# Loading four row tiles ahead of a weight, and taking each part of the weight for all tiles

### What does this kernel compute?

```python
def attn(x, Wk, Wq, Wv):
    K = x @ Wk;  Q = x @ Wq;  V = x @ Wv
    scores = einsum('bnd,bmd->bnm', Q, K) / sqrt(d)
    scores = where(causal, scores, -inf)
    return softmax(scores) @ V

def ffn(x, weight_q, weight_scale, bias):      # weight_q is int8
    x_scale = max(max(abs(x), -1), EPS) / 127
    x_q = clip(round(x / x_scale), -128, 127)
    return (x_q @ weight_q.T) * x_scale * weight_scale + bias

x = x + attn(layernorm(x), Wk, Wq, Wv)
x = x + ffn(layernorm(x), weight_q, weight_scale, bias)
```

### What does the change do?

The load of Wv waits until the rows of tile 0 have landed, so rows of tiles 0 to 3 are ahead of it. Rows of tiles 4, 5 and 6 are issued when parts 3, 4 and 6 of Wv have landed; before, tiles 4 and 5 followed parts 4 and 6, and tile 6 went out behind tile 5. TensorE transposes tiles 0 and 1 before any values and takes the parts of Wv for more tiles at a time, with 98 idle turns in place of 132. VectorE takes the statistics of tiles 0 and 1 before it normalizes tile 0, and ScalarE copies values of the first four groups together, after the copies of tiles 0 to 3.

```diff
@@ sync_program
             for t in range(NT):
-                if t in (4, 5):
-                    sy.wait_ge(sem[f"d_wv{(4, 6)[t - 4]}"], 16)
+                if NT0 <= t < NT0 + 3:
+                    sy.wait_ge(sem[f"d_wv{(3, 4, 6)[t - NT0]}"], 16)
                 if t >= NX:
                     sy.wait_ge(sem["s_xn"], t - NX + 1)
@@ gpsimd_program
+            wait_x(g, 0)
             for p in range(8):
                 g.dma_start(wvs[:, p * D:(p + 1) * D],
                             wv_h[p * 128:(p + 1) * 128, :]).then_inc(sem[f"d_wv{p}"], 16)
@@ tensor_program
             te.wait_ge(sem["d_ident"], 16)
-            idle_turns(75)
+            idle_turns(68)
             transposes(0)
-            idle_turns(16)
+            idle_turns(4)
+            transposes(1)
+            idle_turns(4)
             first_values(0, 0, (0,))
-            idle_turns(18)
-            first_values(0, 1, (0,))
-            transposes(1)
-            idle_turns(15)
+            idle_turns(8)
             first_values(0, 0, (1,))
-            first_values(0, 1, (1,))
-            idle_turns(8)
+            idle_turns(14)
             transposes(2)
+            first_values(0, 1, (0, 1))
+            first_values(0, 0, (2,))
+            first_values(0, 1, (2,))
             first_values(0, 2, (0, 1))
-            first_values(0, 3, (0, 1))
-            for q in range(4):
-                first_values(0, q, (2,))
             transposes(3)
-            first_values(1, 0, (0, 1, 2))
-            first_values(1, 1, (0, 1, 2))
+            first_values(0, 2, (2,))
+            first_values(0, 3, (0, 1, 2))
             for q in range(4):
                 first_values(0, q, (3,))
-            first_values(1, 0, (3,))
-            first_values(1, 1, (3,))
-            first_values(1, 2, (0, 1, 2, 3))
-            first_values(1, 3, (0, 1))
+            for q in range(3):
+                first_values(1, q, (0, 1, 2, 3))
             transposes(4)
-            first_values(1, 3, (2, 3))
+            first_values(1, 3, (0, 1, 2, 3))
@@ vector_program
-            for t in range(NT):
+            stats(0)
+            stats(1)
+            normalize(0)
+            normalize(1)
+            for t in range(2, NT):
                 stats(t)
@@ scalar_program
-            for t in range(NT0):
-                rstd(t)
-                if t < NT0 - 1:
-                    copy_out(t)
-            copy_values((0, 1))
-            copy_out(NT0 - 1)
-            copy_values((2, 3))
-            rstd(NT0)
-            copy_values((4, 5))
-            copy_out(NT0)
-            rstd(NT0 + 1)
-            copy_values((6, 7))
-            copy_out(NT0 + 1)
+            rstd(0)
+            rstd(1)
+            copy_out(0)
+            copy_out(1)
+            rstd(2)
+            copy_out(2)
+            rstd(3)
+            copy_out(3)
+            copy_values((0, 1, 2, 3))
+            rstd(4)
+            copy_out(4)
+            copy_values((4, 5, 6, 7))
+            rstd(5)
+            copy_out(5)
```

### Where does the old version spend its time?

The page is one execution under the profiler, slowest core; times in us unless marked ns, Lnnn a source line. Parts: engine busy times, 40 slices in busy tenths (PEclk is TensorE's granted clock), DMA queues, the critical chain, the costliest instruction groups (busy, mean ns, idle before and its releaser), DMA issues.

```text
span 347.9 us, 5547 instructions; the slowest of 8 cores (346.2 to 347.9 us)
## 1 busy us (share of the span) xinstructions
PE 330.7 (95%) x1747; PEld 162.4 (47%) x1780; DVE 202.1 (58%) x369; ACT 113.4 (33%) x214; POOL 84.6 (24%) x52
## 2 busy tenths in 40 slices
PE   6788999999999999999999999999999999999784
PEld 6643555554444444444454444444445544444241
DVE  1634777730533333422354578777868878787874
ACT  1444443431000000220374244344454344353530
POOL 5003200001000000000201145543535534345552
PEclk9999999999999999999999999999999999999899
DMA  5999999944300000070232346855545775536134
GB/s 126 229 167 288 239 255 202 170 150 141 102 0 1 2 0 2 0 185 2 56 81 81 46 111 151 201 164 136 141 123 167 175 188 125 155 89 176 32 122 181
DMA packets 44732, 43.16 MB, mean 124 GB/s; under 512 B 34080, under 2 KB 34080, under 8 KB 44704
## 3 DMA queue, kind: packets, MB, share of 16 engines
q1 hardware_dynamic: 40336, 34.41, 36.4%
q0 software_dynamic: 4368, 8.39, 14.0%
HBM read 31.52 MB, written 8.39 MB: 115 GB/s over the span
## 4 chain that ended last, share of the span: by engine, by line
PE 84%; DMA 7%; DVE 4%; issue 3%; ACT 1%; POOL 1%; DVEq 0%; ACTq 0%; SPq 0%; POOLq 0%
PE psF L342 25%; PE psF L452 17%; PE psF L468 16%; PE psBF L481 13%; PE psBF L435 8%; DMA wv_sb<-wv 6%; PE psF L356 3%; PE psBF L326 2%; DMA xbuf<-x 1%; DVE st L632 1%; DVE xq L588 1%; POOL wv_sb L286 1%; DVE st L608 1%; DVE st L529 0%; ACT A_sb L745 0%
## 5 line engine op out<-in xcount | busy, mean ns | idle before, releaser
L301 POOL TENSOR_TENSOR x1b<-x,bb_sb 128x1024 f32<-128x1024 f32 x15 | 35.3, 2351 | 163.5 <-DVE x L600 163.5
L452 PE MATMUL psF<-xnT,QT 128*128 128x512 bf16 (+3 forms) x316 | 61.1, 347 | 0.2
L468 PE MATMUL psF<-Vt,AT_sb 128*128 128x512 bf16 x262 | 60.1, 379 | 0.5
L481 PE MATMUL psBF<-wqt_sb,xqT 128*128 128x512 bf16 x237 | 54.7, 383 | 2.5 <-DVE t L625 2.4
L755 ACT ACTIVATE A_sb<-psF,st 128x1024 bf16<-128x1024 f32 (+7 forms) x24 | 20.6, 859 | 84.4 <-DVE st L569 79.0
L452 PEld LDWEIGHTS psF<-xnT,QT 128*128 128x128 bf16 x320 | 30.2, 98 | 30.5
L342 PE MATMUL psF<-wv_sb,xnT 128*128 128x512 bf16 x187 | 43.0, 379 | 0.8 <-ACT xnT L715 0.5
L468 PEld LDWEIGHTS psF<-Vt,AT_sb 128*128 128x128 bf16 x272 | 26.0, 98 | 29.5 <-issue 0.3
L481 PEld LDWEIGHTS psBF<-wqt_sb,xqT 128*128 128x128 bf16 x240 | 23.5, 98 | 30.9 <-issue 3.3
L308 POOL TENSOR_TENSOR outf<-t,x1b 128x1024 f32<-128x1024 f32 x13 | 30.6, 2354 | 17.1 <-DVE t L625 17.1
L600 DVE SCALAR_TENSOR_TENSOR x<-psF,st,xr 128x512 f32<-128x512 f32 x32 | 23.3, 747 | 18.0 <-PE psF L468 17.8
(11 more groups left out here) (61 smaller groups left out, 301.8 us busy)
## 6 DMA issues: line engine op xcount, KB each, us to landing
xbuf<-x SPq DMA_DIRECT2D x16, 512.0 KB, 8.9
xr<-x SPq DMA_DIRECT2D x16, 512.0 KB, 4.4
y<-outf SPq DMA_DIRECT2D x15, 512.0 KB, 3.3
wv_sb<-wv POOLq DMA_DIRECT2D x8, 256.0 KB, 18.0
wqT_sb<-wqT POOLq DMA_DIRECT2D x4, 512.0 KB, 26.1
wkT_sb<-wkT POOLq DMA_DIRECT2D x4, 512.0 KB, 29.0
wqt_sb<-wqt POOLq DMA_DIRECT2D x1, 2048.0 KB, 10.7
wsb_sb<-wsb SPq DMA_DIRECT2D x1, 512.0 KB, 3.8
```

The costliest lines, as they stand in the source:

```text
L301: g.tensor_add(x1b_of(h)[:], x1[h % 2][:], bb[:]).then_inc(sem["s_x1b"], 1)
L452: ins = te.matmul(psS[k][:, b:b + n], QT[:, kc * S + ti * 128: kc * S + (ti + 1) * 128], xnT[:, c0:c0 + n], start=(kc == 0), stop=(kc == K ...
L468: ins = te.matmul(psMM[:, sl * 512:(sl + 1) * 512], AT_sb[h % 2][:, jj, :], Vt[:, jj * D + sl * 512: jj * D + (sl + 1) * 512], start=(jj = ...
L481: ins = te.matmul(psFF[:, sl * 512:(sl + 1) * 512], xqT_of(j)[:, kc, :], wqt[:, kc * D + sl * 512: kc * D + (sl + 1) * 512], start=(kc == ...
```

### How long did it take before?

| | |
|---|---|
| time, median of 3 runs | 349.02 us (lowest 348.89) |
| time of the profiled execution | 349.55 us |
| its span on the slowest core | 347.9 us (346.2 to 347.9 over the cores) |
| granted clock of TensorE, mean of a core | 0.991 to 0.998 of full speed |
| TensorE busy (matmul) | 330.7 us, 95% of the span |
| chain that ended last, by engine | TensorE 84%, DMA 7%, VectorE 4% |
| chain, DMA of Wv / of the rows | 6% / 1% |
| TensorE busy in tenths, first six slices of 8.7 us | 6 7 8 8 9 9 |
| DMA busy in tenths, first eleven slices of 8.7 us | 5 9 9 9 9 9 9 9 4 4 3 |

### What was predicted before the run?

The prediction took TensorE to bound most of the kernel, but transfers its first 34 us. The march through the tiles would begin at 29.4 in place of 33.78 us: 349.0 - 4.4 = 344.6 us, range 342.0 to 348.5.

### What happened to the run time?

The kernel now needs 1.0% more time.

The change makes the kernel slower: 352.55 us (median of 4 runs) against 349.05 us, a ratio of 1.0105 with a 95% interval of 1.0087 to 1.0123. The forecast was 344.6 us. Some executions of these kernels, before and changed alike, fall into a slower state (407 to 414 us); ratios are taken over the others alone, so a ratio need not be the quotient of the medians beside it.

What follows compares the result with a forecast made beforehand.

Steps and rivals of the forecast that it cites:

- Tiles 4 and 5 are there by then, and their wait leaves the path: Start of the kernel: when the last part of Wv lands, at 27 to 28.5 us, tiles 4 and 5 have already landed.
- TensorE's own work: Before the march: 64 products, 14.5 us, and three transposes, 1.8 us; begun near 13 us, ending near 29.3 us.
- its bound by the transfers, 29.8 us: Before the march: last part of Wv at 28 us plus eight products, 1.8 us, ends near 29.8 us.
- the 29.4 it went on with: Start of the regular march through the tiles: 29.4 us in place of 33.78, 4.4 us saved.
- the transfers set the pace of the first part: First 34 us: transfers, not TensorE, set the pace; the regular march begins only at 33.78 us before the change.
- what comes after only shifts: After the first 34 us: the rest should only shift, so the 4.4 us gain should last to the end.
- near 76: Next weights: their transfers are busy until about 70 us in both orders, before TensorE wants them near 76 us.
- The way named for a slower kernel: Wv, issued near 7.4 us, lags up to 21.6 us; last part near 33 us, march at 34.8, about 350 us.
- the 27 to 28.5 of the estimate: Landing of the last part of Wv after the change, in us; about 27 us before.
- within 2% of before: Whole kernel: time within 2% of before, chance 0.83; faster by over 2% 0.12, slower by over 2% 0.05.

### Why was the prediction wrong?

The forecast was 344.6 us, faster than before; measured were 352.55 us against 349.05.

**The main cause of the slowdown is ScalarE's order behind tile 4, which the forecast never looked at.** The change puts `rstd` of tile 5, two short instructions, which VectorE and then TensorE wait for, behind four copies of values that nobody was seen to wait for (2.06 us). The diff shows it; the account of the change given ahead of the forecast names the copies of the first four groups alone, and these are the next four. TensorE then waited 1.62 us before the transposes of tile 5 on seven of eight cores, and the way from the transposes of tile 4 to those of tile 5 grew from 3.72 to 5.77 us (mean of the cores). With `rstd` alone put ahead of the copies, the way was 3.90 us, the mean span fell from 349.8 to 347.7 us and the kernel took 351.12 us (1.0034 times the time of before, in place of 1.0105). With the same order put into the kernel before, two copies in between, the way grew to 4.84 us and it took 350.48 us. It was still 5.70 us with the old order of the transfers, and 5.68 us with TensorE's last products moved ahead of tile 4: whatever TensorE or the transfers did, ScalarE's chain (copy of tile 4, four copies, `rstd`) set it. Of the 2.6 us that the mean span grew, 1.87 us went with that one line (5.77 to 3.90). It is the main cause in the kernel that has both halves of the change. The other half alone, the new order of the transfers with the old order of the work, took 352.75 us (1.0097) by another way: the transposes of tile 4 came 2.1 us later, and the way to tile 5 stayed at 3.80 us.

The Trainium skill's page "PSUM — Partial Sum Buffer" (section "Engine vs sequencer instructions") says that ScalarE's queue is strictly first in, first out. The trace agrees: on core 4 the statistics of tile 5 were done at 33.86 us (33.65 + 0.21), and `rstd` ran at 36.12, right behind the fourth copy.

**"Tiles 4 and 5 are there by then, and their wait leaves the path" was the step of the sum that failed.** The rows of tile 4 were issued 2.9 us sooner and took 8.34 us in place of 4.97, so VectorE could start on them at 28.72 us on the slowest core, against 28.30 before, and in the mean of the cores at 27.84 against 27.07; TensorE waited 2.14 us for them. Issued behind part 3, they are on their way together with parts 4 to 7 of Wv; that this made them slow is argued, not shown. The sum also left out what stands between rows that have landed and transposes that begin: statistics, `rstd` and normalizing took 3.6 us on that core (28.63 to 32.24). That the wait hangs on when they are issued is shown by the run that issued them behind part 0, with `rstd` early: they were there at 22.6 to 25.1 us, the wait was gone on all eight cores, and the transposes of tile 4 started at 29.70 us in the mean in place of 31.18. The length of a load is not a constant: the forecast took rows for landed as soon as they were issued a little sooner.

The Trainium skill's page "DMA: Bandwidth & Descriptors" (section "Queues, rings and completion order") says that each DMA engine takes turns, packet by packet, between the queues it has work for. The two lengths above, 4.97 and 8.34 us for the same 512 KB, do not speak against it; no run here shows the turns themselves.

**TensorE's own work was put too early.** "Begun near 13 us, it ends near 29.3" left 27.1 us for the transposes of tile 4 (29.3 less eight products and the transposes). On the slowest core the first products began at 14.48 us, and those before tile 4 were through at 30.1: 3.0 us late. With the wait of 2.14 us that makes 32.24 us, 5.1 us behind the forecast; the transposes of tile 5 came 7.6 us behind it (38.65 against 31.0, that is 29.3 and eight products), so the larger share of the miss of 7.9 us lies ahead of tile 4. The transposes of tile 1 and its statistics now stand ahead of the first product, and on five of eight cores TensorE waited 1.29 to 2.86 us for part 0 of Wv, where no core before waited for Wv ahead of its first product; the first products began at 13.2 to 15.1 us over the cores, 11.5 to 12.8 before. A smaller slip is in the sum itself: its bound by the transfers, 29.8 us, was later than the 29.4 it went on with.

**What was right:** that the transfers set the pace of the first part, and that what comes after only shifts. From the transposes of tile 5 to the end it takes 312.4 to 313.2 us on every core of both kernels. (The slowest core before took up the next weights at 80.1 us, not near 76, which leaves them more room still.) The way named for a slower kernel, a last part of Wv near 33 us, did not happen: it landed by 28.4 us on the slowest core, inside the 27 to 28.5 of the estimate. The time stayed within 2% of before, as the forecast held most likely, but on the other side of it.

**The clock is not the main cause, but the slowest core goes with it.** On the slowest core TensorE ran at 0.51 of its clock from 33 to 36.5 us, behind the wait of 2.14 us, and its way between tiles 4 and 5 was 6.41 us against 5.68 on the others. In each of the four executions of the changed kernel the slowest core had the lowest or second lowest mean clock of the eight (0.988 to 0.990). From 10 to 20 us three cores had a granted clock of 0.83, where all had 1.00 before. But a core at 1.00 in both stretches took 350.7 us, and a change of ScalarE's order alone took the wait away.

What stays open is the rest. With `rstd` early the kernel is still 0.34% slower than before (1.0003 to 1.0065), and it was not separated how much of that is the wait for tile 4, how much the late start of TensorE's products and how much the clock of single cores.

### What carries over to other kernels?

When a change reorders several engines' programs, follow for each of them what now stands ahead of the smallest instruction that another engine waits for; here an `rstd` of two short instructions, put behind four copies, cost 1.9 us of TensorE's time. A transfer that is issued sooner among others that are under way need not land sooner: ask what it shares the way with, and add the work that stands between its landing and its use. And the time is that of the slowest core, so look at all cores before a mean is taken for a gain.

### What was not expected?

Some cores had an early stretch at the lower clock level and others of the same execution had not, and the length of TensorE's waits ahead of it does not tell which. In the run with tile 4 issued behind part 0 and `rstd` early, core 2 waited 3.30 us for its first tile and 1.17 us for Wv, and its granted clock was 0.50 (1.2 of 2.4 GHz) from 15 to 20 us; core 4 waited 1.46 and 1.47 us and kept 1.00 there. But core 5, with 1.59 and 2.46 us, had a mean of 0.66, and core 4 of the changed kernel waited 2.94 us for its first tile and kept 1.00 from 10 to 20 us. What decides it stays open. The cores of one execution lay 3.9 us apart (344.5 to 348.4 us), where the kernel before had 1.7 (346.2 to 347.9), and a mean span 1.1 us shorter went with a time 0.25% longer. Before, the granted clock was 1.00 on all cores from 10 to 20 us.

The two halves of the change do not add: the new order of the transfers alone made the kernel 0.97% slower, the new order of the work alone 0.74%, and both together 1.05%.
